# A loop over batches with five iterations in its body, constant ring places and a hint at its end

## What was changed

The loop's body holds five iterations, and it runs 5 times instead of 25. Five iterations are 40 steps, a whole number of turns of the ring of 10, so the ring's place is a constant in each copy (`turn` stands for `it`). The loop is given the argument `hint_back_edge=True`, and it is made through `nc.Fori` for one engine.

```diff
+UNROLL = 5
         def iterations(eng, iteration):
+            assert STEPS * UNROLL % RING == 0 and (nb - 7) % UNROLL == 0
             for it in range(-1, 5):
-                iteration(it, flags(it, nb))
-            with eng.Fori(5, nb - 2) as it:
-                iteration(it, set("LPAFBCMD"))
+                iteration(it, flags(it, nb), it % UNROLL)
+            with nc.Fori(1, (nb - 2) // UNROLL, engines=[eng.engine], hint_back_edge=True) as rounds:
+                for k in range(UNROLL):
+                    iteration(rounds * UNROLL + k, set("LPAFBCMD"), k)
             for it in range(nb - 2, nb + 3):
-                iteration(it, flags(it, nb))
+                iteration(it, flags(it, nb), it % UNROLL)
@@ ScalarE, step
-                    values_out(STEPS * (it + (n > 0)) + (n - 1) % STEPS)
+                    values_out(STEPS * (turn + (n > 0)) + (n - 1) % STEPS)
@@ TensorE, step
-                    attend((n - 1) % STEPS, (STEPS * it + n - 1) % RING, last_of_batch=(n == 0))
+                    attend((n - 1) % STEPS, (STEPS * turn + n - 1) % RING, last_of_batch=(n == 0))
```

More of the change, by code:

```diff
@@ L437, in load_tiles, with iteration @@
                     sp.dma_start(wst[i][q][:, :], a["experts"][bass.ds(first_weight, P), :]).then_inc(wst_full[i], 16)
-            def iteration(it, on):
+            def iteration(it, on, turn):
                 if "L" in on:
@@ L628, in pad_regions, with step @@
                                             in_=pad[:, :], in_offset=None).then_inc(padded, 16)
-            def step(it, n, on):
+            def step(it, n, on, turn):
                 if live(it, n, -1):
@@ L679, in step, with iteration @@
                     rows_written()
-            def iteration(it, on):
+            def iteration(it, on, turn):
                 for n in range(STEPS):
-                    step(it, n, on)
+                    step(it, n, on, turn)
             iterations(pool, iteration)
```

## The computation

```python
# block 0: 16 heads of 64, 64 memory keys, heads mixed before and after softmax, best 64 keys kept
dots = einsum('bhid,bhjd->bhij', q, k) * SCALE
dots = einsum('bhij,hk->bkij', dots, pre_proj)
dots = where(causal, mask_value, dots)
kth = top_k(dots, 64)[0][..., -1:]
attn = softmax(where(dots < kth, mask_value, dots))
attn = einsum('bhij,hk->bkij', attn, post_proj)
x = layernorm(x + einsum('bhij,bhjd->bhid', attn, v) @ Wout.T + bout)
x = layernorm(x + channel_mix(x))            # sigmoid gate, squared relu
# block 1: 16 heads of 8 with rotary positions, then 8 experts, top 1
x = layernorm(x + attention_rope(x))
x = layernorm(x + gate * (relu(x @ W1[e] + b1[e]) @ W2[e] + b2[e]))
```

## Where the time went without the edit

| what | value |
|---|---|
| time, median of 3 runs | 4634.11 us (4628.21 to 4642.57) |
| profiled execution, its own time | 4620.06 us |
| its span | 4618.3 us |
| instructions | 100,200 |
| TensorE matmul busy | 3956.3 us (86%) |
| VectorE busy | 3890.5 us (84%) |
| ScalarE busy | 3095.9 us (67%) |
| GpSimd busy | 2541.2 us (55%) |
| instruction queues q14 and q8 | 5.67 MB and 0.93 MB |
| granted TensorE clock, mean | 0.819 |

### Profiler output for the unedited kernel

How to read it: one execution, slowest core, us unless ns; L and a number is a source line. 1 busy time by engine, 2 the same in 40 slices (tenths; PEclk the granted TensorE clock), 3 DMA queues, 4 the chain that set the end, 5 groups by cost and what they waited for, 6 DMA issues and landing times. The chain is left out here.

```text
span 4618.3 us, 100200 instructions
## 1 busy us (share of the span) xinstructions
PE 3956.3 (86%) x23118; PEld 3441.6 (75%) x23118; DVE 3890.5 (84%) x13316; ACT 3095.9 (67%) x8940; POOL 2541.2 (55%) x5854
## 2 busy tenths in 40 slices
PE   7777989988898888898879888898988889888866
PEld 5456878877787787787768778787877777777755
DVE  2489999899999999999999999999999999999322
ACT  0467777777777777777667777777777777776322
POOL 0266665566656566556556665665566665656222
PEclk9888887788888888888888888888888888887655
DMA  1000000000000000000000000000000000000012
GB/s 35 4 4 4 4 17 5 16 18 16 17 16 18 16 17 6 16 17 16 17 15 17 16 7 16 17 16 17 16 17 17 17 6 16 16 17 15 15 51 90
DMA packets 53745, 80.40 MB, mean 17 GB/s; under 512 B 9308, under 2 KB 40418, under 8 KB 52996
## 3 DMA queue, kind: packets, MB, share of 16 engines
q1 hardware_dynamic: 48132, 64.79, 4.7%
q0 software_dynamic: 4864, 9.00, 0.6%
HBM read 64.78 MB, written 10.10 MB: 16 GB/s over the span
## 5 line engine op out<-in xcount | busy, mean ns | idle before, releaser
L548 POOL TENSOR_SCALAR Pr<-Pr,rsumA 128x192 f32<-128x192 f32 (+1 forms) x1024 | 520.4, 525 | 688.1 <-POOLq L541 685.6
L481 POOL TENSOR_TENSOR work<-work,S 128x512 f32<-128x512 f32 x512 | 656.3, 1282 | 224.7 <-POOLq L520 151.0
L962 DVE SCALAR_TENSOR_TENSOR work<-S,threshold,taken 128x192 f32<-128x192 f32 (+1 forms) x1024 | 738.0, 772 | 7.8 <-DVEq L960 7.8
L1452 PEld LDWEIGHTS pv_bank<-vals,E1T 128*128 128x128 f32 x4096 | 671.4, 256 | 15.5 <-issue 12.8
L1452 PE MATMUL pv_bank<-vals,E1T 128*128 128x9 f32 x4096 | 663.3, 300 | 2.9 <-PEq L1445 1.6
L704 ACT ACTIVATE PT<-bank 128x512 f32<-128x512 f32 x512 | 298.0, 600 | 534.2 <-ACTq L778 532.7
L1417 PE MATMUL acc_bank<-vals,PT 128*128 (+1 forms) x3072 | 576.3, 362 | 0.0
L1417 PEld LDWEIGHTS acc_bank<-vals,PT 128*128 128x128 f32 x3072 | 556.8, 277 | 0.0
L823 ACT ACTIVATE signs<-S,neg_t 128x192 f32<-128x192 f32 (+1 forms) x1024 | 510.9, 526 | 18.8 <-ACTq L819 18.6
L813 ACT ACTIVATE E<-S,neg_top 128x192 f32<-128x192 f32 (+1 forms) x1024 | 435.4, 498 | 107.2 <-ACTq L810 106.5
L823 ACT ACTIVATE signs<-S,fit 128x192 f32<-128x192 f32 (+1 forms) x1024 | 505.4, 500 | 0.7 <-ACTq L819 0.4
(11 more groups left out here) (223 smaller groups left out, 8380.4 us busy)
## 6 DMA issues: line engine op xcount, KB each, us to landing
wst<-experts_dram SPq DMA_DIRECT2D x70, 578.0 KB, 4.1
vals<-experts_dram SPq DMA_DIRECT2D x10, 578.0 KB, 4.2
xs<-sorted_dram SPq DMA_DIRECT2D x70, 65.0 KB
xload<-L_attn_x_dram SPq DMA_DIRECT2D x32, 128.0 KB, 2.1
xres<-L_attn_x_dram SPq DMA_DIRECT2D x32, 128.0 KB, 2.1
out_dram<-yout,ids_i POOLq DMA_INDIRECT x80, 2.4
sorted_dram<-xrow,slot_i POOLq DMA_INDIRECT x64, 2.4
keys<-sorted_dram SPq DMA_DIRECT2D x10, 65.0 KB, 2.4
```

The lines of the kernel that those rows point to most:

```text
L481: pool.tensor_tensor(work[:, h, :], work[:, h, :], S[n % AHEAD][:, h, :], ALU.add).then_inc(below_ready, 1)
L548: last = pool.tensor_scalar(probs, probs, rsumA[m % 2][:, u:u + 1], 1.0, ALU.mult, ALU.mult)
L962: last = dve.scalar_tensor_tensor(out=work[:, h, c0:c1], in0=S[n % AHEAD][:, h, c0:c1], scalar=threshold[:, u:u + 1], in1=taken[:, 0:1].br ...
L1452: last = pe.matmul(pv[:, t, h, :], E1T[i][:, jt, t, :], vals1[:, jt, h, :], start=(jt == 0), stop=(jt == T - 1))
```

## Timing with the edit

The kernel needs nearly the same time, 0.35% less.

| | before | after |
|---|---|---|
| time, median of 17 runs each | 4630.48 us (4618.37 to 4642.57) | 4612.61 us (4604.56 to 4629.10) |
| ratio, 95% interval | | 0.9965 (0.9955 to 0.9974) |
| profiled execution, its own time | 4620.06 us | 4624.38 us |
| its span | 4618.3 us | 4622.6 us |
| granted TensorE clock in it | 0.819 | 0.813 |

The change gains 0.35%, 18 us. The profiled execution of the kernel after is one of its slower ones, 12 us over its median, and that of the kernel before is 10 us under its own, so the two profiles do not show the gain. The 17 executions of the change mostly follow the mean granted clock: 4604.56 us at 0.819, 4612.36 at 0.818, 4620.42 at 0.814, 4629.10 at 0.812.

The account below looks back on a forecast made before the run. The prediction took VectorE to set the pace in the loop, busy 915.27 of 1,000 us. Its terms, 58 us for twenty jumps and 5 to 10 us for the hint, were summed as 4634 less 62, 4572 us, range 4550 to 4596.

Parts of the forecast that it names:

- That the jump back costs VectorE 2.9 us, and goes: At the loop's end: about 2.9 us of VectorE's 3.16 us idle belong to the jump; 20 of 25 jumps go, 58 us.
- That the hint would take 1 to 2 us off each jump left: At the five jumps said to remain: the hint may save 1 to 2 us each, another 5 to 10 us.
- 58 and 5 to 10 us: At the loop's jumps: 58 us for twenty jumps removed, 5 to 10 us for the hint on the remaining five.
- That nothing else on VectorE would grow: In the loop: the forecast sum had no term for added VectorE time; the longer body should cost nothing in fetching.
- That VectorE sets the pace, so that its pause counts in full: In the loop: VectorE, busy 915.27 of 1,000 us, sets the pace; twenty pauses of 2.9 us count as 58 us.
- That a mean over a stretch tells who has slack: In the loop: VectorE is busy 915.27 of 1,000 us; TensorE and ScalarE have slack, so saving their register work gains nothing.
- That TensorE's clock needed no term: Over the whole kernel: the forecast sum, 4634 less 62 us, had no term for TensorE's clock.
- The other side, fetching a longer body: In the loop's 200 steps: fetching adds 0.35 us each on VectorE, 70 us, giving about 4642 us; chance of slower 0.03.

## Review

### Why the prediction missed

The prediction was 4572 us with a range of 4550 to 4596; the time is 4612.61 us. It forecast the right side, and a gain of 62 us where 18 were had. It gave a chance of 0.93 to a gain of over 0.3%; the 0.35% measured meets that narrowly, and not because the pause counted as forecast.

The main cause: VectorE does not set the pace alone. Most of the idle time that was taken from it came back while TensorE was near its own limit, as waits for TensorE and as VectorE instructions that lasted longer. With most of the second block's value products left out on TensorE, the same change gained 45 us instead of 18.

- **That the jump back costs VectorE 2.9 us, and goes.** Right in size. The gap at the boundary was 3.1 to 3.4 us in all 24 boundaries between loop iterations, and is 0.26 us inside the longer body. The count was off by one: 25 turns have 24 jumps back, and the longer body leaves 4 of them.
- **That the hint would take 1 to 2 us off each jump left.** No row stood behind that term. It measured 2.2 us: 0.92 to 0.97 us remain. But with the hint entering the loop shows a gap of 1.50 us instead of 0.34, and 15 of the 200 step starts in the loop show some 0.64 us instead of 0.26 (10 do in the longer body without the hint, none in the kernel before). In all, the list of waits ahead of the first reduction has 61 us less (189.4 to 128.0). The prediction's own terms, 58 and 5 to 10 us, add to 63 to 68 and not to 62.
- **That nothing else on VectorE would grow.** Wrong by about 17 us of idle time. With the hint, the branch around the repair takes 125 ns instead of 63, and the idle time behind it grew by 0.58 us an iteration, 15 us in the loop, and by some 2 us behind it. Without the hint the branch takes 67 ns. The longer body is not at fault: with the hint and one iteration in the body it takes 121 ns too. The Trainium skill, page "Advanced Engine Details and Errata", section "Control Flow Timing", gives a compare-and-branch about 108 ns; here it measured 63 to 67 ns without the hint and 121 to 125 ns with it, so the measurement decides.
- **That VectorE sets the pace, so that its pause counts in full.** This is the step that failed, and the main cause. In the profiled executions VectorE waits 61 us less ahead of the first reduction, but 43 us more ahead of the rotary products of step 6. Its waits for the experts' outputs, the router's logits and the tokens' places fell by 22 us, and its own instructions lasted 22 us longer for the same work (3890.5 to 3912.5 us). With most of the second block's value products taken off TensorE, the kernel before fell from 4627.6 to 4538.2 us though VectorE's own work and its pauses at the jumps were the same. The change then gained 45 us instead of 18; there was no wait ahead of the rotary products in the loop and VectorE's work did not last longer (3880.2 and 3879.1 us). Adding 2.29 us of work to VectorE in each of 25 iterations, 47 us of delay at the boundary, cost the whole kernel 27 us, and 38 us with TensorE relieved. With the added work 6 us of small pauses at other step starts went away. So VectorE's time is worth some 0.4 to 0.7 of its price here (18 of 44 us gained, 27 of 41 us paid).
- **That a mean over a stretch tells who has slack.** The prediction read 915 us busy of 1,000 and gave TensorE slack. TensorE was busy 873 of 1,000 at a mean clock of 0.83, an average of stretches at full and at half clock. In one execution of the kernel before with the hint alone, two iterations of the same code took 126.3 us (clock 1.00 ahead of step 6, no wait) and 129.7 us (clock 0.63, VectorE waits 1.80 us and its own work lasts 1.15 us longer). In the profiled execution of the change a half-clock stretch lay ahead of step 6 in iteration after iteration, from some 89 to 100 us behind the iteration's start, and nearly all of its iterations took 129.4 to 130.0 us. In the kernel before the stretches lay beside that place, at some 77 to 87 and 107 to 118 us in nearly every iteration of the loop. VectorE waited ahead of the rotary products in one of the 25, and the periods, with the pause still in them, went from 128.7 to 130.9 us, but for the one with a repair.
- **That TensorE's clock needed no term.** The 17 executions of the change, at mean clocks from 0.811 to 0.819, span 25 us, more than the gain. By the Trainium skill, page "TensorE: Matmul & The Clock Gate", section "Terms", the cost of throttled time is that time multiplied by the part of the clock that is held back. This case agrees roughly for a single group of matmuls: the eight score matmuls took 2.08 us in a half-clock stretch and 1.13 us at full clock, 0.95 us more, and half of 2.08 is 1.04.
- **The other side, fetching a longer body.** It did not come: without the hint the longer body is at 0.9936 of the kernel before, its branch takes 67 ns against 63, and its boundaries inside the body show 0.26 us (0.63 us at one in each turn). The argument for it, though, was weak. It took 66 bytes for each instruction as a sign that all code is fetched anew in each turn, but the one-iteration body with the hint moved 4.25 MB for nearly the same instructions, and the longer one with it 7.89 MB.

The sum of the parts, in VectorE's time: 61 us of pause gone, less 17 us for slower branches, leaves 44. Of this 18 were gained, and 45 of 47 with most of the value products taken off TensorE. The missing 26 us are thus tied to what TensorE had to do. The two profiled executions of the whole kernels, one fast and one slow, differ by 4 us the other way, so how the 26 us divide at the medians between waits and longer instructions is not known.

What stays open: why the half-clock stretches keep to one place of an iteration in some executions, and whether the pause at the jump itself kept them from the place ahead of step 6. The relief of TensorE changed both its work and its clock (0.819 to 0.830), so how the 26 us divide between the two was not separated. Nor was it shown why VectorE's instructions last longer in some iterations. Unrolling without the hint measured 0.9936 (0.9917 to 0.9956), the whole change 0.9965 (0.9955 to 0.9974): that the hint is a net loss beside the longer body is likely from the branches, and not shown by the times.

### What to carry to other kernels

Where two engines are both near the limit, price a pause taken from one by the slack of the other in its slow stretches, not by its mean: here 2.9 us an iteration bought less than 1. When one engine no longer waits in one place, look at all its waits and at how long its own instructions last, as the gain may go back there. A cheap test is to add a known amount of work to the engine that is thought to set the pace and see how much of it is paid. A body several times as long removes most of the jumps, and VectorE's pause with them; look at what a hint does to the other branches in the loop before paying for both.

### What the runs showed of the hardware

- A jump back at a loop's end idled VectorE 3.1 to 3.4 us without a hint and 0.92 to 0.99 us with it; the same boundary in straight code 0.26 us. Leaving the loop showed 0.42 to 0.44 us, entering it 0.34 us without the hint and 1.50 us with it.
- With the hint the conditional branch of VectorE around the repair took about twice as long, a median of 63 to 67 ns without it and 121 to 125 ns with it, and this in bodies of one and of five iterations.
- The same VectorE work does not always take the same time: the threshold products (L962) took 22.7 us in an iteration that lasted 126.3 us and 23.6 us in one that lasted 129.7 us, in one execution.
- The amount of code moved does not follow the number of instructions: 6.60 MB before, 4.25 MB with the hint alone, 7.89 MB after the change, all with 98,900 to 100,400 instructions.
